# Row products of the third and fourth layer as pairs of 64-row tiles, and one maximum instruction for both row banks

## The diff under test

In layers "x" and "2" the eight row products of a group are ordered as four pairs. The two of a pair belong to the two halves of the rows (hp 1 and hp 0), and each now contracts 64 rows instead of 128, at its own half of the array, into its own bank. TensorE issues both at the tick of the first, after waiting until both banks are read. VectorE skips the first tick of a pair and at the second reduces both banks in one instruction, 128 x 2 x 512 to 128 x 2, which sets both banks free. As the rows with the shift are no longer part of these products, the two transfers that cleared them ahead of each layer, and the wait for them, are gone. The score products keep their 128 rows.

```diff
+        if _s.layer in "x2":
+            _units = [(hp, qt, j) for qt in range(2) for j in range(2) for hp in (1, 0)]
+        while _cur in ROW_AT:
+            _cur += 1
         for _hp, _qt, _j in _units:
-            while _cur in ROW_AT:
-                _cur += 1
             ROW_AT[_cur] = Row(_group, _hp, _qt, _j)
             _cur += 1
...
-                    for hp in range(2):
-                        nothing = k_tiles[66:68, 0, 0, :, :].bitcast(F32).rearrange("p g n -> p (g n)")
-                        sp.dma_start(q_tiles[shift_rows(hp), b, hp, :, :, :].bitcast(F32).rearrange("p g j q -> p (g j q)"),
-                                     nothing).then_inc(q_cleared[b], 16)
...
-                    pe.wait_ge(row_free, r.n - R_BANKS + (2 if s.layer == "3" and r.j == 0 else 1))
-                first = r.hp == r.qt == r.j == 0
+                    together = s.layer == "3" and r.j == 0 or s.layer in "x2" and r.hp == 1
+                    pe.wait_ge(row_free, r.n - R_BANKS + (2 if together else 1))
+                first = r.qt == r.j == 0 and r.hp == (1 if s.layer in "x2" else 0)
...
-                        pe.wait_ge(q_cleared[s.b], 32 if s.layer == "x" else 64)
...
-                else:
+                elif s.layer == "s":
                     pe.matmul(to[:, 0:s.keys], q_tiles[:, s.b, r.hp, g.g, r.j, q], k_tiles[:, s.b, r.hp, g.g, 0:s.keys],
                               start=True, stop=True).then_inc(row_full, 1)
+                else:
+                    rows = slice(r.hp * HW, (r.hp + 1) * HW)
+                    pe.matmul(to[:, 0:s.keys], q_tiles[rows, s.b, r.hp, g.g, r.j, q], k_tiles[rows, s.b, r.hp, g.g, 0:s.keys],
+                              start=True, stop=True, tile_position=(r.hp * HW, 0)).then_inc(row_full, 1)
...
-                    if r.group.slot.layer != "3":
+                    layer = r.group.slot.layer
+                    if layer in "0s":
                         row(r)
-                    elif r.j == 0:
+                    elif (r.j == 0 if layer == "3" else r.hp == 1):
                         row(r)
                         row(ROW_AT[t + 1])
...
+                if s.layer in "x2" and r.hp == 1:
+                    return
                 dve.wait_ge(row_full, r.n + 1)
...
-                if s.layer in "0x2":
+                if s.layer in "x2":
+                    dve.tensor_reduce(row_max[:, g.n % 2, k - 1:k + 1], ps_r[:, :, :], AX.X, ALU.max,
+                                      negate=True).then_inc(row_free, 2)
+                    return
+                if s.layer == "0":
                     dve.tensor_reduce(to, src[:, 0:SK], AX.X, ALU.max, negate=True).then_inc(row_free, 1)
                     return
```

More of the change, by code:

```diff
@@ L579, in program @@
         k_out = {k: sem("keys_out_" + k) for k in "x2"}
-        q_cleared = [sem(f"shift_rows_cleared_{b}") for b in range(B)]
         k_back = [sem(f"keys_back_{b}") for b in range(B)]
@@ L1095, in _ @@
                     row(r)
-                    if r.group.slot.layer in "0sx2" and r.qt == 1 and (r.group.slot.layer == "0" or r.hp == r.j == 1):
+                    if r.group.slot.layer in "0sx2" and r.qt == 1 and (
+                            r.group.slot.layer == "0" or r.j == 1 and r.hp == (1 if r.group.slot.layer == "s" else 0)):
                         split(r.group, r)
```

## The program it belongs to

```python
# the block that holds layers "s" (self) and "x" (cross)
q = _split_heads(x @ q_w.T + q_b)
kx, vx = jnp.split(mem @ kv_w.T + kv_b, 2, axis=-1)
kx, vx = (_split_heads(kx), _split_heads(vx))
ca = _merge_heads(_sdpa(q, kx, vx)) @ cross_out_w.T + cross_out_b
x = _layernorm(x + ca, ln2_g, ln2_b)
...
# the block that holds layer "2"
q = layernorm(q_x, ln_q_g, ln_q_b) @ Wq.T
kv = layernorm(kv_x, ln_kv_g, ln_kv_b) @ Wkv.T
...
attn = jax.nn.softmax(jnp.einsum('bhqd,bhkd->bhqk', q, k) * scale, axis=-1)
out = jnp.einsum('bhqk,bhkd->bhqd', attn, v)
```

## Baseline

| | |
|---|---|
| time, median of 3 runs | 471.23 us (470.8 to 471.64) |
| profiled execution: its own time / its span | 471.7 us / 469.7 us |
| granted TensorE clock, mean | 0.982 of full |
| TensorE busy | 408.8 us (87%) |
| VectorE busy | 272.7 us (58%) |
| ScalarE busy | 256.1 us (55%) |
| L718, row products of layers "s", "x", "2" | 192 matmuls, 85.3 us busy |
| L944, maxima of layers "0", "x", "2" | 132 reductions, 88.1 us busy |

### Profiler output for the unedited kernel

How to read it: one execution, slowest core, us unless ns; L and a number is a source line. 1 busy time by engine, 2 the same in 40 slices (tenths; PEclk the granted TensorE clock), 3 DMA queues, 4 the chain that set the end, 5 groups by cost and what they waited for, 6 DMA issues and landing times.

```text
span 469.7 us, 6638 instructions
## 1 busy us (share of the span) xinstructions
PE 408.8 (87%) x2309; PEld 236.3 (50%) x2310; DVE 272.7 (58%) x670; ACT 256.1 (55%) x444; POOL 37.5 (8%) x28
## 2 busy tenths in 40 slices
PE   6898889878889998798989898887879999999984
PEld 2466555654454555344555445544435555555452
DVE  5435555557768677425755657664336667467641
ACT  2215355655656667564657567457446365566641
POOL 9932003200000000000000000000000000000000
PEclk9989889999999999999999999999989999999998
DMA  8603410161321050015000100000000000000000
GB/s 308 282 1 91 125 52 2 37 147 46 61 33 45 17 78 1 0 47 92 1 0 1 45 1 1 2 0 1 0 1 0 2 1 1 0 12 2 1 1 11
DMA packets 8896, 18.23 MB, mean 39 GB/s; under 512 B 1552, under 2 KB 6672, under 8 KB 8208
## 3 DMA queue, kind: packets, MB, share of 16 engines
q1 hardware_dynamic: 8864, 17.81, 14.6%
HBM read 11.12 MB, written 2.36 MB: 29 GB/s over the span
## 4 chain that ended last, share of the span: by engine, by line
PE 69%; DVE 14%; ACT 8%; issue 6%; DMA 2%; SPq 1%; DVEq 0%; ACTq 0%
PE ps_o L833 8%; PE ps_r L718 6%; PE ps_r L715 6%; PE ps_t L888 6%; PE ps_o L905 5%; PE ps_t L752 5%; DVE row_max L944 4%; PE ps_t L806 3%; PE ps_t L801 3%; PE ps_g L866 3%; PE ps_t L729 2%; PE ps_g L849 2%; PE ps_t L774 2%; PE ps_t L786 2%; PE ps_g L874 2%
## 5 line engine op out<-in xcount | busy, mean ns | idle before, releaser
L944 DVE TENSOR_REDUCE row_max<-ps_r 128x1 f32<-128x512 f32 x132 | 88.1, 686 | 28.8 <-PE ps_r L718 23.4
L718 PE MATMUL ps_r<-k_tiles,q_tiles 128*128 128x512 f32 (+1 forms) x192 | 85.3, 459 | 18.5 <-DVE row_max L944 8.1
L1119 ACT ACTIVATE probs<-ps_t 128x1024 f32<-128x1024 f32 x66 | 67.2, 1018 | 39.8 <-PE ps_t L752 30.9
L1219 ACT ACTIVATE probs<-biased,neg_max 128x512 f32<-128x512 f32 x64 | 46.2, 722 | 42.5 <-DVE neg_max L958 42.3
L718 PEld LDWEIGHTS ps_r<-k_tiles,q_tiles 128*128 128x128 f32 x192 | 35.9, 188 | 53.0 <-DVE row_max L944 25.8
L752 PE MATMUL ps_t<-q_tiles,k_tiles 128*128 128x512 f32 x160 | 54.6, 422 | 0.2 <-ACT probs L1119 0.2
L958 DVE CUSTOM_DVE_ANT_0 biased<-ps_r,neg_mask 128x512 f32<-128x512 f32 x64 | 42.2, 686 | 19.1 <-PE ps_r L715 18.3
L888 PEld LDWEIGHTS ps_t<-w_sb,probs 128*128 128x128 f32 x256 | 28.0, 140 | 22.3 <-issue 12.1
L888 PE MATMUL ps_t<-w_sb,probs 128*128 128x128 f32 x256 | 34.2, 277 | 3.8 <-ACT probs L1219 3.3
L948 DVE CUSTOM_DVE_ANT_0 biased<-ps_r,dist_b 128x256 bf16<-128x256 f32 x64 | 25.6, 422 | 19.2 <-PE ps_r L718 16.9
L752 PEld LDWEIGHTS ps_t<-q_tiles,k_tiles 128*128 128x128 f32 x160 | 29.7, 189 | 10.9 <-issue 2.9
(11 more groups left out here) (153 smaller groups left out, 600.3 us busy)
## 6 DMA issues: line engine op xcount, KB each, us to landing
w_sb<-rest_w SPq DMA_DIRECT2D x1, 4224.0 KB, 16.8
k_tiles<-k_dram_x SPq DMA_DIRECT2D x16, 128.0 KB, 5.3
q_tiles<-hidden SPq DMA_DIRECT2D x32, 64.0 KB, 2.0
k_tiles<-k_dram SPq DMA_DIRECT2D x16, 128.0 KB, 4.8
q_tiles<-hidden SPq DMA_DIRECT2D x8, 128.0 KB, 3.3
k_tiles<-ctx_n SPq DMA_DIRECT2D x4, 256.0 KB, 3.9
w_sb<-early_w SPq DMA_DIRECT2D x1, 832.0 KB, 6.6
ctx_sb<-ctx_t SPq DMA_DIRECT2D x1, 512.0 KB, 4.7
```

The costliest lines, as they stand in the source:

```text
L718: pe.matmul(to[:, 0:s.keys], q_tiles[:, s.b, r.hp, g.g, r.j, q], k_tiles[:, s.b, r.hp, g.g, 0:s.keys], start=True, stop=True).then_inc(row ...
L944: dve.tensor_reduce(to, src[:, 0:SK], AX.X, ALU.max, negate=True).then_inc(row_free, 1)
L1119: ins = act.activation(to.rearrange("p c j q -> p (c j q)"), flat, ACT.Exp)
L1219: act.activation(probs3[:, u.n % 3, :], biased3[:, u.n % 2, :], ACT.Exp, bias=neg_max3[:, u.n % 16:u.n % 16 + 1], scale=-1.0, accum_out=ro ...
```

## Measured

Run time went up by 16.0%.

The changed kernel takes 548.09 us (543.96 to 549.3) against 471.44 us: 1.160 times as long, 95% interval 1.153 to 1.167. The profiled execution took 543.96 us, with a span of 542.2 us and a mean granted TensorE clock of 0.900 instead of 0.982.

What follows compares the result with a forecast made beforehand. Steady groups, with TensorE almost never idle before, were to be held by TensorE and VectorE waiting on both banks: +6.5 us there, -2.5 us in nine other groups, against 471.44 us before; forecast 475.5 us, 465 to 484.

Steps and rivals of the forecast that it cites:

- The direction: Whole kernel: predicted slower, with chance 0.66, against faster 0.27 and the same 0.07.
- the steady loop: About seven steady groups, third and fourth layer: turn of 1.97 us, 8.4 us a group against 7.46, +6.5 us.
- the stretches beside glue: The other nine groups, with last-layer projections or glue: TensorE work fills the wait, perhaps 0.3 us saved each, -2.5 us.
- The saving of a pair: Row products on TensorE, third and fourth layer: 0.47 us for a pair, 0.2 us saved per pair.
- 13 us of possible saving: TensorE, third and fourth layer: 0.2 us saved on each of 64 pairs, 13 us at most.
- the strongest rival: Other work fills nearly every wait, TensorE keeps most of 0.2 us per pair: 462 us; faster had chance 0.27.

## Afterwards

### Why the prediction was wrong

The prediction had 475.5 us, 465 to 484, and the kernel took 548.09 us. The direction and the steady loop were right; the stretches beside glue were judged the wrong way round, and they carry most of the loss. The steady loop was to cost 6.5 us of the 76.7 that were lost; most of the rest comes from a cost that the prediction did not have.

**The main cause.** TensorE may start a pair of row products only when both banks are read, and the one instruction that reads them stands on VectorE behind the glue steps (bias, scale, residual, feed-forward) of both ticks of the pair. Those steps wait for TensorE and ScalarE. In the kernel before, a row product needed only the bank filled two products earlier, so TensorE could run ahead of such a step by a product, and its waits for the reductions came to 8.1 us. After the change they came to 52.0 us. With the reduction alone moved ahead of the glue steps, to the first tick of the pair, and all else as changed, the kernel took 485.03 us: 63.1 of the 76.7 us of loss are gone. The opposite test agrees: pairs and one reduction behind the glue, but with the old 128-row products, took 533.47 us, some 60 us more than the kernel before.

**The step that failed.** Nine groups of heads, those with glue or projections for the last layer beside them, were put at a saving of 0.3 us each, -2.5 us in all, because TensorE would have work to fill the wait. Instead the eight groups that lost most lost 3.8 to 11.8 us each, 57.4 us together; one took 25.01 us instead of 13.19. The wait was priced as if the reduction followed the row products at once. It did in steady stretches; beside glue one reduction came 6.3 us after its pair was issued (343.38 to 349.63 in the trace), as VectorE took the bias steps that stand ahead of it first. The order of instructions on VectorE, which the code gives, should have been read beside the trace.

**The clock was not in the sum.** Over the two layers the mean granted clock fell from 1.00 to 0.83, with stretches at 0.50, which is 1.2 instead of 2.4 GHz. With the reduction moved it was 0.98 for the same TensorE instructions. Of the 59.6 us that the two versions differ over this stretch, 31.6 are TensorE's busy time (203.71 against 172.09) and 28.0 its idle time, so about half of that difference came as slower matmuls. The lower clock appears where TensorE waited much and not in the steady stretch (1.00 from 160 to 180 us). The Trainium skill, TensorE: Matmul & The Clock Gate, in the part on the HAM clock gate ("What's actually happening"), has the clock set by how busy TensorE has been recently. These traces fit that as far as they go. Two kernels, run once each, leave the cause open: score products issued a second and third time beside the glue raised the mean clock only from 0.900 to 0.924, and the time to 561.8 us; and the pairs with 128-row products left TensorE idle for 68.2 us of the stretch instead of 64.4, but at a clock of 0.92 instead of 0.83. So that the waits bring the low clock is supported by the moved reduction and not isolated, and the 64-row tiles may have a part in it.

**The loop of a steady group was right.** Forecast: a turn of 1.97 us and a group of 8.4 us instead of 7.46. Measured: 1.91 and 8.45 us, with 1.22 us for the reduction of 1024 elements, as estimated.

**The saving of a pair was mis-sized.** A pair was put at 0.47 us of TensorE time against 0.68 for two single products. It takes 0.43, but the score products behind and ahead of it use 128 rows. In a kernel with single 64-row products, in the new order of the eight rows, a change of tile height and back added 0.28 us, 0.20 of it after the score products, and that kernel took 495.26 us against 473.07. So by estimate 0.43 + 0.20 = 0.63 us stand against 0.68, and of the 13 us of possible saving about 3 are left (64 x 0.05). No run came near the strongest rival, 462 us by that saving: even with the reduction out of the way of the glue the kernel stays 12 to 14 us slower than before.

### What to carry to other kernels

Before two buffers are coupled to save an instruction, look at what stands ahead of the reader in its own queue: with both buffers behind one instruction, every wait of an earlier instruction of that engine becomes a wait of the writer. Put the instruction that frees the buffers as early in its engine's order as its data allow; here that alone was worth 63.1 us. Price a switch between tile heights beside what the smaller tiles save, and read the granted clock where TensorE stalls: here about half of what that move gave back was busy time of TensorE, at a higher clock.

### What was not expected of the hardware

Changing from 128-row to 64-row products and back cost 0.28 us per pair of changes, with the weight load no longer hidden under the matmul before; the kernel with 64-row products one at a time, in a new order of the rows, was 22 us slower in all than with 128-row products of the same length. And where TensorE waited for VectorE beside the glue, its granted clock went to 0.50 for 4 us and more, and over the two layers the same instructions were busy for 31.6 us more than with the reduction moved. With 128-row products and as much idle time the clock of the stretch was 0.92 instead of 0.83, which is not explained.
